# Edge network of a graph layer: work by half chunks, statistics aggregated in two parts, mask rows loaded earlier

### What does this kernel compute?

```python
h = jnp.maximum(_layernorm(x), 0.0)
x = x + attention_layer(h, src, dst, W, a)          # 64 -> 64
h = jnp.maximum(_layernorm(x), 0.0)
# second layer
z = concatenate([h[src], edge_attr], axis=1) @ W1a + b1a     # E x 128
z = relu((z - z.mean(0)) * rsqrt(z.var(0) + 1e-5) * g1a + be1a)
s = segment_sum(z @ W2a + b2a, dst, N)
y = concatenate([h, s], axis=1) @ W1b + b1b
y = relu(batch_norm(y, g1b, be1b)) @ W2b + b2b
x = x + y
```

### What does the change do?

The semaphore of the gathers is split in two for each buffer, one for the first eight gathers of a chunk and one for the last eight. TensorE transposes and multiplies quarters 0 and 1 when the first half has landed and then waits for the second; ScalarE evicts in that order and stages the next indices after both halves. `bn_aggr` over the first 96 chunks is issued ahead of the statistics of the last two, a second one covers these two, and six operations on single columns join both. The first four mask rows are loaded in the edge phase, each behind its load of `z`, no longer in the block after it.

```diff
--- before.py
+++ after.py
@@ -928,7 +928,7 @@
 
 
         s_att = sems("s_att")
-        s_mrow = sems("s_mrow")
+        s_mrow = [sems("s_mrow_early"), sems("s_mrow_late")]
         s_tail = sem("s_tail")
         s_t, s_tc = sems("s_t"), sems("s_tc")
         s_z, s_zc, s_zb = sems("s_z"), sems("s_zc"), sems("s_zb")
@@ -979,10 +979,22 @@
 
         z_rows = [work[:, C * Q * 6 + b * CE // 2:C * Q * 6 + (b + 1) * CE // 2] for b in range(2)]
 
+        def combined(share):
+
+            mean, var = norm[:, 0:1], norm[:, 1:2]
+            mean1, var1, mean2, var2, apart, tmp = [norm[:, k:k + 1] for k in range(6, 12)]
+            V(nc.vector.tensor_tensor(apart, mean1, mean2, ALU.subtract))
+            V(nc.vector.tensor_scalar(tmp, var2, 1.0 - share, None, ALU.mult))
+            V(nc.vector.scalar_tensor_tensor(mean, apart, share, mean2, ALU.mult, ALU.add))
+            V(nc.vector.scalar_tensor_tensor(tmp, var1, share, tmp, ALU.mult, ALU.add))
+            V(nc.vector.scalar_tensor_tensor(apart, apart, share * (1.0 - share), apart, ALU.mult, ALU.mult))
+            V(nc.vector.tensor_tensor(var, tmp, apart, ALU.add))
+
         def norm_of(dve, act_done, stats, real, padded, gamma, beta, done, positive):
 
             mean, var, m2, tmp, scale, shift = [norm[:, k:k + 1] for k in (0, 1, 2, 3, 4, 5)]
-            V(nc.vector.bn_aggr(norm[:, 0:2], stats))
+            if stats is not None:
+                V(nc.vector.bn_aggr(norm[:, 0:2], stats))
             V(nc.vector.tensor_scalar(mean, mean, padded / real, None, ALU.mult))
             V(nc.vector.tensor_tensor(m2, mean, mean, ALU.mult))
             V(nc.vector.tensor_scalar(m2, m2, -(padded - real) / padded, None, ALU.mult))
@@ -1009,7 +1021,7 @@
                         pool.wait_ge(idx_ready[b], ready)
                         freed(pool, s_t[b], used)
                         for j in range(J):
-                            gather(edge_in[b][:, j, 0:D], h1_table, b, j, s_mrow[b])
+                            gather(edge_in[b][:, j, 0:D], h1_table, b, j, s_mrow[2 * j // J][b])
 
                 in_turns(pool, C // 2, turn)
 
@@ -1084,6 +1096,7 @@
                         sp.wait_ge(s_zr[k - 2], C // 2 * 2)
                     sp.wait_ge(s_zs[k % 2], 16 * (k // 2 + 1))
                     load_z(sp, k, k)
+                    load_go(sp, k, k)
                 sp.wait_ge(s_byp, 48)
                 sp.wait_ge(s_hzs[0], 16 * (NG - 2))
                 sp.wait_ge(s_hzs[1], 32)
@@ -1137,7 +1150,7 @@
                             if q % 2:
                                 last.then_inc(s_zr[b], 1)
 
-                        pe.wait_ge(s_mrow[b], t * (16 * J) + 16 * J)
+                        pe.wait_ge(s_mrow[0][b], t * (8 * J) + 8 * J)
                         pe.wait_ge(s_att[b], t * 32 + 32)
 
                         transposes(0)
@@ -1149,12 +1162,13 @@
                         elif b == 0 and more:
                             pe.wait_ge(s_hzc, t + AHEAD)
                         product(0)
-                        transposes(2)
                         freed(pe, s_zrc[1 - b], turned(t, b, 1))
                         by_edge(0)
                         product(1)
+                        by_edge(1)
+                        pe.wait_ge(s_mrow[1][b], t * (8 * J) + 8 * J)
+                        transposes(2)
                         transposes(3)
-                        by_edge(1)
                         product(2)
                         by_edge(2)
                         product(3)
@@ -1212,13 +1226,14 @@
 
                         freed(act, s_zr[b], t * 2)
                         copy_t(0)
-                        act.wait_ge(s_mrow[b], t * (16 * J) + 16 * J)
-                        stage(b, J, src_t[:, cols(t, b, J, 2)])
                         copy_t(1)
                         freed(act, s_zs[b], t * 16)
                         copy_z(0)
+                        copy_z(1)
+                        for half in range(2):
+                            act.wait_ge(s_mrow[half][b], t * (8 * J) + 8 * J)
+                        stage(b, J, src_t[:, cols(t, b, J, 2)])
                         copy_t(2)
-                        copy_z(1)
                         copy_t(3)
                         copy_z(2)
                         copy_z(3)
@@ -1285,13 +1300,17 @@
                 in_turns(dve, C // 2 - 1, turn)
                 dve.wait_ge(s_t[1], (C // 2 - 1) * Q)
                 nc.vector.memset(edge_in[1][64:P, :, D:P], 0.0).then_inc(s_tail, 1)
+                dve.wait_ge(s_zb[1], (C // 2 - 1) * Q)
+                V(nc.vector.bn_aggr(norm[:, 6:8], bn[:, 0:(C - 2) * Q * 6]))
                 for b in range(2):
                     first = (C - 2 + b) * Q
                     stats(C // 2 - 1, b, lambda q: slice((first + q) * 6, (first + q + 1) * 6))
                     if b == 0:
                         even_rows(C // 2 - 1, b)
                 dve.wait_ge(s_zb[1], C // 2 * Q)
-                norm_of(dve, s_sd1, bn, E, EP, vecs[:, 1:2], vecs[:, 2:3], s_bn1, True)
+                V(nc.vector.bn_aggr(norm[:, 8:10], bn[:, (C - 2) * Q * 6:C * Q * 6]))
+                combined((C - 2) / C)
+                norm_of(dve, s_sd1, None, E, EP, vecs[:, 1:2], vecs[:, 2:3], s_bn1, True)
                 even_rows(C // 2 - 1, 1)
 
 
@@ -1363,8 +1382,6 @@
             def _(sp):
                 for b in range(2):
                     store_rows(sp, C - 2 + b, b, C // 2 - 1)
-                for k in range(4):
-                    load_go(sp, k, k)
                 for b in range(2):
                     sp.wait_ge(s_zs[b], 16 * (C // 2))
```

### What does the profiler show before the change?

The page is one execution under the profiler, slowest core; times in us unless marked ns, Lnnn a source line. Parts: engine busy times, 40 slices in busy tenths (PEclk is TensorE's granted clock), DMA queues, the critical chain, the costliest instruction groups (busy, mean ns, idle before and its releaser), DMA issues. The chain is left out here.

```text
span 4779.4 us, 51273 instructions
## 1 busy us (share of the span) xinstructions
PE 2696.3 (56%) x13018; PEld 1767.6 (37%) x13018; DVE 2268.7 (47%) x6967; ACT 1618.1 (34%) x3259; POOL 3282.9 (69%) x3445
## 2 busy tenths in 40 slices
PE   4444444444444444305778777777777777756666
PEld 3334434333443343302333333333333333333335
DVE  6666666666666666653222222222222222377884
ACT  4333222222222222322333333333333333366662
POOL 3777777777777777766777777777777777572240
PEclk7666666666666666656888888888888888855556
DMA  3222222222222222234555444444444444499983
GB/s 82 62 54 54 54 54 54 54 54 54 54 54 54 54 54 54 53 51 135 149 149 147 132 132 132 132 132 132 132 132 132 132 132 132 142 354 348 341 320 119
DMA packets 435139, 571.92 MB, mean 120 GB/s; under 512 B 309037, under 2 KB 313448, under 8 KB 409389
## 3 DMA queue, kind: packets, MB, share of 16 engines
q1 hardware_dynamic: 324988, 451.63, 29.3%
q0 software_dynamic: 109824, 120.01, 12.0%
q10 hardware_dynamic: 304, 0.03, 0.0%
HBM read 293.06 MB, written 278.35 MB: 120 GB/s over the span
## 5 line engine op out<-in xcount | busy, mean ns | idle before, releaser
L278 POOL DMA_INDIRECT work<-node_table,idx x1568 | 1485.2, 947 | 539.7 <-issue 465.6
L278 POOL DMA_INDIRECT big<-h_table,idx x1568 | 1483.1, 946 | 494.7 <-issue 472.3
L711 PE MATMUL banks<-tgt_n,big 128*128 128x98 f32 x3136 | 618.8, 389 | 901.5 <-ACT big L576 901.5
L1279 DVE BATCH_NORM_STATS2 work<-banks 128x512 f32 (+1 forms) x392 | 273.9, 699 | 1440.5 <-PE banks L1122 1440.5
L711 PEld LDWEIGHTS banks<-tgt_n,big 128*128 128x128 f32 x3136 | 602.5, 300 | 918.4 <-ACT big L576 918.4
L1210 ACT COPY big<-banks 128x512 f32<-128x512 f32 x392 | 405.0, 1033 | 794.3 <-PE banks L1126 792.4
L1113 PE MATMUL banks<-ident,big 128*128 128x128 f32 x1568 | 275.6, 318 | 455.5 <-DMA big<-h_table,idx 454.9
L660 DVE SCALAR_TENSOR_TENSOR work<-work,expo 128x65 f32<-128x65 f32 x1568 | 453.6, 289 | 74.9 <-ACT work L587 1.7
L582 ACT ACTIVATE expo<-expd 128x32 f32<-128x32 f32 x98 | 22.5, 229 | 1365.5 <-DVE expd L648 1365.5
L1122 PE MATMUL banks<-big,w1a 128*128 128x512 f32 x784 | 453.8, 663 | 18.1 <-ACT big L1205 18.1
L631 DVE CUSTOM_DVE_ANT_0 big<-banks,big 128x98 f32<-128x98 f32 x1568 | 289.0, 255 | 299.3 <-PE banks L711 299.2
(11 more groups left out here) (237 smaller groups left out, 3118.0 us busy)
## 6 DMA issues: line engine op xcount, KB each, us to landing
z_rows_d<-big SPq DMA_DIRECT2D x98, 1024.0 KB, 4.1
big<-z_rows_d SPq DMA_DIRECT2D x98, 1024.0 KB
att_sums<-work SPq DMA_DIRECT2D x98, 528.0 KB
even_table<-work SPq DMA_DIRECT2D x98, 512.0 KB, 5.8
z_rows_d<-work SPq DMA_DIRECT2D x98, 512.0 KB, 5.5
big<-in_edge_attr_dram SPq DMA_DIRECT2D x97, 512.0 KB
work<-node_table,idx POOLq DMA_INDIRECT x1568
big<-h_table,idx POOLq DMA_INDIRECT x1568
```

Of the source, the lines that this page charges most:

```text
L278: nc.gpsimd.indirect_dma_start(tile, None, table_, bass.IndirectOffsetOnAxis(ap=idx[b][:, i:i + 1], axis=0)).then_inc(signal, 16)
L711: last = nc.tensor.matmul(scores_of(j), hot_t[:, j * P:(j + 1) * P], tgt_n[:, :], start=True, stop=True)
L1279: nc.vector.bn_stats(bn[:, n(q)], bank[2 + q % 2][:, :]).then_inc(s_zb[b], 1)
```

### How long did it take before?

| | |
|---|---|
| median of 3 runs | 4785.51 us |
| lowest, highest | 4783.43, 4793.38 us |
| the profiled execution | 4781.14 us, its span 4779.4 us |
| busy PE / DVE / ACT / POOL | 56% / 47% / 34% / 69% |
| mean granted clock of TensorE | 0.715 |

### What did the forecast say?

GpSimd's gather issue was taken to pace the edge phase, with the transfer train limiting its tail: 6.4 + 1.8 = 8.2 us off 4785.5 gave 4777.3 us, range 4769 to 4784.

### Did it help?

About level: a run takes 0.18% less time than it did.

The changed kernel takes 4776.11 us (median of 19 runs, 4774.13 to 4783.98) beside 4785.10 us for the kernel before on the same chip: ratio 0.9982, 95% interval 0.9975 to 0.9989, so 8.6 us by the ratio and 9.0 us by the medians. The profiled execution of the changed kernel happened to be its slowest (4783.98 us). It was late already when the edge phase began, in code that the change does not touch: the first gather of the phase starts at 2198.2 us instead of 2190.8, and the median gather takes 947 ns instead of 944, in the attention phase too. The two traces are therefore compared by distances from the last gather on, written G from here: the time at which the edge phase's last gather starts on GpSimd.

The account below looks back on a forecast made before the run.

Parts of the forecast that it names:

- Half chunks buy nothing in the steady part: Edge phase: GpSimd's issue of gathers sets the pace, so working on landed half chunks gains nothing in 97 of 98 chunks.
- The last chunk's compute is halved: Edge phase tail: 12.83 us from the last chunk's transposes to complete statistics; doing the first half ahead takes off 6.4 us.
- The 10.77 us aggregation: Edge phase tail: the aggregation leaves the path but is not added to the gain, since the transfer train becomes the limit.
- Early mask rows: Scan stage start: ScalarE has rectified before the transfer train ends, so the pair sum follows the landing at once, 1.84 us.
- The transfers follow the last chunk's store and become the limit: Edge phase end: the transfer train, some 16 us, moves by 6.4 us with the last store, then limits regardless of scale.
- The scan stage keeps the head start and cannot enlarge it: Scan stage behind the tail: DMA engines busy throughout (1.00), so it only keeps the head start.
- The even rows did not overtake the loads: Transfer train at the edge phase's end: the gain would be larger if the even-row store overtook the loads.
- TensorE at its lower clock at the last half: Last chunk: TensorE, idle between halves, meets the last half at its lower clock; about 3 us lost, 4780 us.
- A chunk longer than its 20 us of gathers: Edge phase: broken work holds TensorE at half clock, chunks exceed their gathers, GpSimd waits; 4800 us, chance of slower 0.05.

### Why was the prediction right?

The forecast was 8.2 us less, to 4777.3 us; the median fell from 4785.10 to 4776.11 us, by 9.0 us, or 8.6 by the ratio of the times. The gain lies in the transfers at the end of the edge phase. Behind the last of the 98 chunks stand its 1 MB store, four 1 MB loads for the scan stage and two 512 KB stores of even rows, and VectorE starts that stage only when the even rows have landed. Half chunks send the last chunk's store off 6.7 us sooner (10.49 us behind the start of the last gather, not 17.21). With them alone the kernel is 5.4 us faster (95% interval of the ratio 0.9980 to 0.9998), and the first pair sum, VectorE's first operation on the rows of the scan stage, starts 6.5 us sooner behind the last gather. Mask rows loaded in the edge phase add about 2 us to that. The split aggregation gives nothing that the runs resolve.

- **Half chunks buy nothing in the steady part.** Forecast from GpSimd's waits, and so it is: the gathers' idle time ends on their own issue, 476.3 us of it, and 1.5 us on TensorE. Between kernels whose gathers take equally long, the phase from first to last gather is equally long: 1959.68 us with whole chunks and 1959.75 with half chunks at 946 ns, 1963.6 us with whole chunks and 1963.5 to 1963.7 with half chunks at 948 ns.
- **The last chunk's compute is halved: 6.4 us forecast.** The trace has 6.7 us (12.83 to 6.13 us from the first transposes behind the last gather to the complete statistics). When half chunks were made alone, 5.4 us of it showed in the time and 6.2 us in the trace, from the last gather to the end.
- **The 10.77 us aggregation was left out of the sum, since the transfers end later.** This was the step that decided the number. Had it counted, the forecast would have been some 9 us lower. With one aggregation put back into the changed kernel the ratio to the kernel before was 0.9983 beside 0.9982, and VectorE's wait for the even-row store shrank from 10.36 to 2.16 us. With whole chunks and the split aggregation and early masks kept, only 1.1 us were gained, and the wait was 10.61 us.
- **Early mask rows, 1.8 us forecast.** They are the difference between the half chunks alone (5.4 us) and half chunks with early masks and one aggregation (7.8 us): 2.3 us by the medians, whose intervals overlap (ratios 0.9989 and 0.9983), and 2.1 us by the start of the first pair sum behind the last gather (30.12 to 28.04), where the trace shows why: with late masks ScalarE's rectification begins only about when the even rows land (4188.40 and 4188.48 with half chunks alone) and holds the pair sum for 2.1 us more, with early masks it is over by then. What early masks give beside a split aggregation was not run alone. In the changed kernel itself the pair sum follows the landing at once (4190.45, 4190.55), as forecast, but the landing comes 18.06 us behind the last chunk's store and not 17.53, so 1.2 us are left between store and pair sum (19.37 to 18.16). This half microsecond goes with the split aggregation: where the even rows are issued 5.3 to 5.4 us behind the last chunk's store, they land at 18.06 and 18.19 us (the second with whole chunks), and where they are issued 13.0 us behind it, with one aggregation, at 17.46 to 17.53 us in three traces. Why is open; nothing was run on it.
- **The sum came out better than its parts.** By the traces the first pair sum starts 7.9 us sooner behind the last gather (36.58 to 28.65), a little less than the 8.2 us forecast; from there to the end it is another 0.7 us shorter (592.4 to 591.7), which no step of the forecast gives and which is no more than the spread between the six traces taken (the kernel before, the changed one and four variants). That the total was met so closely is in part luck.
- **The transfers follow the last chunk's store and become the limit.** So forecast, and so it is. Their length was put at some 16 us; the rows of the kernel before give 17.1 us from the issue of the loads (4168.10 to 4185.18) and 17.5 from the last chunk's store. The sum did not use this number. That the transfers were the limit was tested directly: with the last even rows stored ahead of the four loads, the first pair sum came 5.2 us sooner and the kernel took 4771.05 us, 12.6 us under the kernel before. The Trainium skill, DMA: Bandwidth & Descriptors, section Queues, rings and completion order, states that on each DMA engine descriptors are consumed in ring order, but that a later one may finish its write before an earlier one. The traces fit both halves: the even-row stores issued at 4177.82, behind four loads, held VectorE until 4190.45, and the last one, issued in that variant at 4165.18, ahead of them, held nobody at 4172.03; and in the kernel before, the first mask row, issued at 4181.55 behind the even-row stores, released ScalarE at 4184.83, just before they released VectorE at 4185.18.
- **The scan stage keeps the head start and cannot enlarge it.** From the first pair sum to the end it is 591.4 to 592.8 us in all six traces, while that pair sum starts 23.5 to 36.7 us behind the last gather. The reason given, DMA engines busy throughout, was read from one window of 100 us with a share of 1.00; the windows of the kernel before that follow have 0.95, 0.95, 0.96 and 0.88. The step held, on less evidence than its words claim.
- **The ways to another outcome did not come.** The even rows did not overtake the loads: they landed 12.6 us after their issue (4177.82 to 4190.45). TensorE at its lower clock at the last half (about 3 us) was feared: in this trace the last half ran at the full one, granted clock 1.00. A chunk longer than its 20 us of gathers was the way to slower: TensorE's busy time in 1500 us of the edge phase did grow, from 1098.34 to 1217.96 us, but that is 81% of the stretch, and the gathers went on at their pace.

### What carries over to other kernels?

At the end of a phase list what the next one waits for and also what is queued ahead of it: a long operation that is over before the queue has drained costs nothing, and taking it away only lengthens a wait. What moves the time is starting the queue sooner, or putting the small store that somebody waits for ahead of the large loads; here that was worth about 4 us more (3.6 by the medians less their kernels before, 4.0 by the traces). Splitting a paced phase finer pays in its last piece alone, so its worth is read from the distance between the last arrival and the last result.

### What did the runs show of the hardware?

TensorE's clock fell after pauses of only 3 us. Work on half chunks replaces waits for gathers of up to 10.6 us (453.9 us in 66 waits from 2150 to 4150 us) by shorter ones, the longest 5.1 us. The half begun at 4144.81, after 2.81 us of waiting for a gather, ran at 0.50, which is 1.2 of 2.4 GHz. The half begun at 4125.58, after 3.34 us, ran its eight transposes at the full clock (1.09 us), and its first products slowly (2.08 us for two, where others take 1.02). Rows of the changed kernel:

```profile
4125.58 1.09 PE L1126 MATMUL banks<-ident,big 128*128 128x128 f32 x8 [3.34 <-DMA big<-h_table,idx]
...
4126.91 2.08 PE L1135 MATMUL banks<-big,w1a 128*128 128x512 f32 x2 [0.24 <-ACT big L1219]
...
4144.81 1.97 PE L1126 MATMUL banks<-ident,big 128*128 128x128 f32 x8 [2.81 <-DMA big<-h_table,idx]
```

Windows of the changed kernel (busy us of each engine, PEclk, DMA share, GB/s): the first two cover the second half of the last chunk but one, the third the second half of the last chunk.

```profile
4144.80:4148.00 3.20, 1.97 (x8) 1.57 (x8) 3.17 (x2) 1.38 (x3) 2.44 (x3) 0.50 0.18 31
4148.00:4153.00 5.00, 4.48 (x6) 1.54 (x7) 1.67 (x3) 0.15 (x1) 3.78 (x4) 0.50 0.15 26
...
4164.50:4171.00 6.50, 6.21 (x22) 2.84 (x22) 1.72 (x3) 2.45 (x5) 0.00 (x0) 1.00 0.00 0
```

Groups of the page's fifth part, the same product before and after (busy us, mean ns of one; then the idle time ahead of them):

```profile
L1122 PE MATMUL banks<-big,w1a 128*128 128x512 f32 x784 | 453.8, 663 | 18.1 <-ACT big L1205 18.1
```

```profile
L1135 PE MATMUL banks<-big,w1a 128*128 128x512 f32 x784 | 499.3, 723 | 40.2 <-ACT big L1219 38.1
```

A product takes 723 ns in the mean where it took 663. The granted clock averaged over time, 0.86 in the window from 2600 to 4100 us after and 0.85 before, does not show it: it is an average over pauses as well as work, so the durations have to be read. The Trainium skill, TensorE: Matmul & The Clock Gate, section What's actually happening, says that the throttled state is the default and that activity releases it, which these rows fit. Here it costs nothing that the runs show, as the gathers set the pace.
